# Attention heads with TensorE in steps of two key tiles, exponentials scaled from a register, and the normalisation moved to ScalarE and GpSimd

## The chip, the cores and the metric

The kernel runs on one core of a Trainium2 chip. The metric is the device time of one execution in microseconds (us). The engines are called PE (TensorE), ACT (ScalarE), DVE (VectorE), POOL (GpSimd) and SP (SyncE, which here only issues DMAs).

## The reference

The input x is [8, 1024, 256]. Two layers run one after the other, each with a residual or sum and a layer norm. The first is a selective scan; the change does not touch it. The second, cut to what matters:

```python
qkv = (x @ W_qkv + b_qkv).reshape(B, S, 3, H, hd)        # 16 heads of 16 columns, S = 1024
attn = jnp.einsum('bqhd,bkhd->bhqk', q, k) / jnp.sqrt(hd)
attn = jax.nn.softmax(attn, axis=-1)
attn_out = jnp.einsum('bhqk,bkhd->bqhd', attn, v).reshape(B, S, D)
...                                                       # gate: softmax, best 2 of 8 experts
moe_out = jnp.einsum('bsef,bse->bsf', expert_out, combine)
return attn_out + moe_out
```

## The kernel before, in words

`mamba_phase` runs the first layer for all 8 batches, then `attention_phase` the second. All order in them is written out by hand: each engine has its own instruction stream and waits on counting semaphores. In the attention phase each batch has a stretch of experts (the gate, 30 of 32 expert products, and the row maxima of heads 0 and 1) and a stretch of 16 heads.

One head takes these steps, `h` being the head and `kt` one of 8 tiles of 128 keys:

- **Maxima, two heads ahead.** PE's `scores` (L1308) multiplies a tile of 128 queries with 512 keys, twice for each tile, into one of two pairs of PSUM banks (0 and 1, or 2 and 3). DVE's `take_max` (L1689) takes the row maxima of the pair. The second-oldest reduction must be done before a pair is written again.
- **The maxima become rows.** POOL splits them (`split_max`, L1259 to L1264), PE turns them (`turn_max`, L1339), ACT copies them to `m_rows` (`take_max`, L1588) and SP sends them into `q_st` with four DMAs, so that the turned scores come out of PE with the maximum already subtracted.
- **Turned scores and exponentials.** PE's `scores_t` (L1347) writes [128 keys, 512 queries] into one bank, two halves for each tile. ACT's `exp_unit` (L1575) turns each into probabilities in SBUF, with `scale=e_scale[:, h:h + 1]`, a column in SBUF that holds the same value on each partition.
- **Weighing.** PE's `weigh_v` (L1362) multiplies a tile's probabilities with the head's values and a column of ones, four tiles later (`LAG = 4`), in four column groups of the array, each of fp32 data. It accumulates in bank 6.
- **Turning and normalising.** ACT's `take_o` (L1582) copies bank 6 to `o_sb`, PE's `turn_o` (L1377) turns it (the "turned sums": for each query 16 sums and the row sum), and DVE's `normalise` (L1698, L1700) takes the reciprocal and multiplies into `att`.

Three PSUM banks (4, 5 and 7) form a ring for everything that PE writes besides: each half of `scores_t`, the turned maxima ("rows", after tile 3) and the turned sums ("sums", after tile 5). The order is a list, and before PE writes a bank, `ring_free` waits until the user three places earlier has been read:

```python
RING = (4, 5, 7)
for h in range(HEADS):
    for kt in range(TT):
        USERS += [("probs", h, 2 * kt), ("probs", h, 2 * kt + 1)]
        if kt == 3 and h < HEADS - 1:
            USERS.append(("rows", h + 1, 0))
        if kt == 5 and h:
            USERS.append(("sums", h - 1, 0))
n = SLOT[user] - len(RING)
```

PE's `step` goes through the 8 tiles of a head: two halves of `scores_t`, each followed by one half of `scores` for the head two ahead, then one `weigh_v`. Heads 14 and 15 have no `scores`; in their place they turn the next batch's x (`turn_x`, L1385) and project its q and k (`qk_proj`, L1397), listed in `front`, and DVE reads those from the same pairs of banks. ACT's `take_max` stands after the first half of tile 4.

Of the kernel before, what the change touches and what calls it, by code (L numbers as in the profile page):

```python
# [982 lines left out]
def attention_phase(nc, d):  # L983
    with ExitStack() as ctx:
# [65 lines left out]
        o_sb = sb("o_sb", [P, T // QUARTERS])  # L1050
        r_sum = sb("r_sum", [P, 2, QUARTERS, 1])
        att = sb("att", [P, TT, H])
# [12 lines left out]
        s_qsum = sem("qk_column_sums")  # L1065
        s_qr = sem("qk_scale_chain")
        s_bt = sem("qk_bias_turned")
        s_bc = sem("qk_bias_column_taken")
# [50 lines left out]
        s_rc = sem("row_sum_inverted")  # L1119
        s_nm = sem("head_normalised")  # L1120
        s_at = sem("attention_added")
        s_lns = sem("ln2_step")
# [32 lines left out]
        def ring_bank(user):  # L1155

            return RING[SLOT[user] % 3] if user in SLOT else 7

        block = ctx.enter_context(nc.Block())
# [82 lines left out]
        def _(pool):  # L1242
            pool.sem_inc(s_pv, TT)
            pool.sem_inc(s_pa, 4)
            pool.memset(ones[:, :], 1.0)
# [20 lines left out]
            for b in range(NB):  # L1266
# [17 lines left out]
                def take_v_head(h, first, last):  # L1284
                    pool.wait_ge(s_pv, (b * HEADS + h) * TT + last)
                    pool.tensor_copy(v_h[:, first:last, 0:HD], v_all[:, first:last, h * HD:(h + 1) * HD]).then_inc(s_vh, 1)  # L1286

                for h in range(HEADS):
                    if h < HEADS - 1:
                        split_max(b, h + 1)  # L1290
                    take_v_head(h, 0, 5)
                    take_v_head(h, 5, TT)
                    if h == 0:
                        add_scaled(LAST // 2)

        @block.tensor
        def _(pe):
# [5 lines left out]
            def scores(b, h, qt, half):  # L1303
# [6 lines left out]
                if half == 0:  # L1310
                    mm.then_inc(s_sc, 1)

            def ring_free(b, user):


                n = SLOT[user] - len(RING)
                if n == -3:
                    used(b, LAST - 3)
                elif n == -2:
                    used(b, LAST - 2)  # L1320
                elif n == -1:
                    pe.wait_ge(s_mr, b * HEADS + 2)
                else:
                    kind, h, i = USERS[n]
                    if kind == "probs":
                        pe.wait_ge(s_p, (b * HEADS + h) * (2 * TT) + i + 3)
                    elif kind == "rows":
                        pe.wait_ge(s_mr, b * HEADS + h + 2)
                    else:
                        pe.wait_ge(s_nm, b * HEADS + h + 2)  # L1330

            def turn_max(b, h):

                if h:
                    ring_free(b, ("rows", h, 0))
                else:
                    pe.wait_ge(s_nm, b * HEADS + 1)
                pe.wait_ge(s_mp, (b * HEADS + h + 1) * 2)
# [27 lines left out]
            def turn_o(b, h):  # L1366
# [6 lines left out]
                else:  # L1373
                    pe.wait_ge(s_nm, g + 1)
                    pe.wait_ge(s_p, (g + 1) * (2 * TT) + 2)
# [37 lines left out]
            def step(b, h, before, ahead, front):  # L1413


                turned = ahead or h == HEADS - PRE
                for kt in range(TT):
                    for half in range(2):
                        scores_t(b, h, kt, half)
                        if ahead:  # L1420
                            scores(b, h + PRE, kt, 1 - half)
                    if before and kt < LAG:
                        weigh_v(b, h - 1, TT - LAG + kt)
                    if h == 0 and kt in (0, 2):
                        expert(b, LAST + kt // 2)
                    if kt >= LAG:
                        weigh_v(b, h, kt - LAG)
                    if turned and kt == 3:
                        turn_max(b, h + 1)
                    if before and kt == 5:  # L1430
                        turn_o(b, h - 1)
                    for work, args in front.get(kt, ()):
                        work(b + 1, *args)

# [33 lines left out]
            def experts(b):  # L1468
                for t in range(4, TT):
                    v_proj(b, t)  # L1470
                for t in range(TT):
                    for e2 in range(E // 2):
# [3 lines left out]
                        if u == 3:  # L1476
                            pe.wait_ge(s_nm, b * HEADS + 1)
                        if u == 4:
# [65 lines left out]
        def _(act):  # L1544
            act.sem_inc(s_p, 2)
            act.sem_inc(s_mr, 1)
            act.sem_inc(s_o, 1)
            act.preload_act_table(ACT.Ln)
            act.wait_ge(s_const, CONSTS)
# [21 lines left out]
            def exp_unit(b, h, kt, half):  # L1571
# [3 lines left out]
                act.activation(probs[:, kt, half * HALF:(half + 1) * HALF], ps[:, ring_bank(("probs", h, 2 * kt + half)), :], ACT.Exp,  # L1575
                               scale=e_scale[:, h:h + 1]).then_inc(s_p, 1)

            def take_o(b, h):
                g = b * HEADS + h
                act.wait_ge(s_pv, g * TT + 2 * TT)  # L1580
                act.wait_ge(s_ot, g + 1)
                act.activation(o_sb[:, :], ps[:, 6, 0:T // QUARTERS], ACT.Copy).then_inc(s_o, 1)  # L1582

            def take_max(b, h):
# [15 lines left out]
            def step(b, h, before, turned):  # L1600
                for kt in range(TT):
                    for half in range(2):
# [5 lines left out]
                        if turned and kt == 4 and half == 0:  # L1608
                            take_max(b, h + 1)

            def heads(b):
# [3 lines left out]
                step(b, HEADS - 1, True, False)  # L1615
                take_o(b, HEADS - 1)

            def inv_std(b):
# [15 lines left out]
            def experts(b, late):  # L1634
# [5 lines left out]
                for u in range(1, LAST, 2):  # L1640
# [20 lines left out]
        def _(dve):  # L1661
            dve.sem_inc(s_mx, 2)
            dve.sem_inc(s_ot, 1)
            dve.sem_inc(s_nm, 1)
            dve.wait_ge(s_wq, 16 * 3)
# [24 lines left out]

            def normalise(b, h):
                g = b * HEADS + h
                o = ps[:, ring_bank(("sums", h, 0)), 0:2 * P].rearrange("p (i j c) -> p i j c", i=2, c=VC)
                to = att[:, :, h * HD:(h + 1) * HD].rearrange("p (j i) c -> p i j c", i=2)
                if h == 0:
                    dve.wait_ge(s_done, (b + 1) * 16)
                dve.wait_ge(s_ot, g + 2)
                dve.reciprocal(r_sum[:, :, :, :], o[:, :, :, HD:HD + 1]).then_inc(s_rc, 1)  # L1698
                dve.wait_ge(s_rc, g + 1)
                dve.tensor_tensor(to, o[:, :, :, 0:HD], r_sum[:, :, :, :].broadcast_to([P, 2, QUARTERS, HD]),  # L1700
                                  ALU.mult).then_inc(s_nm, 1)

# [13 lines left out]
            def step(b, h, before):  # L1716
                for qt in range(TT):
# [3 lines left out]
                    if qt == 6 and not before:  # L1721
                        join(b, TT - 1)
                    if qt == 5 and before:
                        normalise(b, h - 1)

            def heads(b, more):
# [7 lines left out]
                normalise(b, HEADS - 3)  # L1734
                if more:
                    for mt in (1, 2, 3):
                        split_qk(b + 1, mt)
                normalise(b, HEADS - 2)
                if more:
                    for t in range(4):  # L1740
                        take_v(b + 1, t)
                normalise(b, HEADS - 1)
            def add_experts(b, first, last):
# [153 lines left out]
            dve.wait_ge(s_qs, 16)  # L1897
            dve.tensor_scalar(e_scale[:, :], e_scale[:, :], HD ** -0.5 / Q_UP ** 2, None, ALU.mult)
            dve.wait_ge(s_w, WEIGHTS)
# [102 lines left out]
```

## Time and profile before

| what | us |
|---|---|
| median of 3 runs | 3707.38 (3702.57 to 3711.19) |
| span of the profiled execution, first to last instruction | 3704.9 |
| scan layer, start to about | 1860 |
| heads of the first batch, first exponential to the end of head 15's exponentials | 1903.67 to about 2075.7 |
| experts between the heads of the first and the second batch | 2075.68 to 2135.09 |

The profile shows one execution. Busy time of an engine is the time in which its records run; PE's records are longer than the time until the next one can start, because matmuls are pipelined, so starts are read rather than lengths. A wait is named by the instruction that waits and the one that released it.

### The profile page before, as it was taken

Reading aid. Unit: us, or ns where it says so; the run is one execution under the profiler, and the core shown is the slowest. Engines: PE = TensorE matmul, PEld = TensorE weight load, DVE = VectorE, ACT = ScalarE, POOL = GpSimd, SP = SyncE. Lnnn points to the kernel's source line nnn. Section 1 sums busy time; section 2 is a strip of 40 time slices with the busy share of each in tenths; the row PEclk is TensorE's granted clock in tenths of the full one; section 3 lists DMA queues with packets and bytes.
Section 4 is the critical chain, followed back from the end, with each engine's and each line's share of the span. In section 5 each row is a group of like instructions: output and inputs, shape, how many; then the busy total and the mean of one; then the engine's idle time right before and its main releaser. Section 6 shows DMA issues by size and latency. Waiting matters only on the chain.

```text
span 3704.9 us, 119843 instructions
## 1 busy us (share of the span) xinstructions
PE 3461.2 (93%) x52062; PEld 1579.2 (43%) x52062; DVE 3253.8 (88%) x3103; ACT 2586.1 (70%) x3896; POOL 1784.5 (48%) x1563
## 2 busy tenths in 40 slices
PE   6999999999999999999599999999999999999997
PEld 3545555555545545555332323324233242332422
DVE  6899989989988998998699797997979979799796
ACT  4665757666565766656359597695976959769598
POOL 5787878878887887878231210312103121031210
PEclk8999999999999999999799999999999999999999
DMA  4444535444444444435350602406024060250600
GB/s 116 127 126 109 147 101 137 122 127 123 108 136 109 135 115 124 127 99 143 86 79 2 92 25 36 80 2 92 25 38 78 2 92 25 36 80 2 92 13 13
DMA packets 145232, 307.76 MB, mean 83 GB/s; under 512 B 24484, under 2 KB 64068, under 8 KB 144452
## 3 DMA queue, kind: packets, MB, share of 16 engines
q1 hardware_dynamic: 144708, 300.10, 35.7%
q8 instruction: 411, 6.73, 0.8%
q14 instruction: 113, 0.93, 0.1%
HBM read 230.68 MB, written 35.13 MB: 72 GB/s over the span
## 4 chain that ended last, share of the span: by engine, by line
PE 17%; ACT 12%; issue 11%; DVE 10%; DMA 0%; ACTq 0%; SPq 0%; DVEq 0%; POOL 0%
ACT probs L1575 12%; PE ps L1362 6%; PE ps L1347 4%; DVE neg_max L1689 3%; PE ps L1397 2%; PE ps L1464 2%; PE ps L1377 1%; PE ps L1409 1%; DVE acc L1841 1%; PE ps L1308 1%; DVE att L1748 1%; DVE acc L1829 1%; DVE acc L1774 1%; DVE x1T L1671 1%; DVE x1T L1669 1%
## 5 line engine op out<-in xcount | busy, mean ns | idle before, releaser
L353 POOL TENSOR_TENSOR z<-z,c_rep 128x1024 f32<-128x1024 f32 x512 | 1412.9, 2771 | 333.8 <-DVE z L891 325.4
L1575 ACT ACTIVATE probs<-ps,e_scale 128x512 f32<-128x512 f32 x2048 | 1242.4, 702 | 113.4 <-PE ps L1347 111.0
L891 DVE TENSOR_TENSOR_SCAN z<-dA,ps 128x1024 f32<-128x1024 f32 x512 | 1157.9, 2278 | 135.2 <-PE ps L411 90.0
L1689 DVE TENSOR_REDUCE neg_max<-ps 128x1 f32<-128x1024 f32 x1024 | 1187.4, 1216 | 42.4 <-PE ps L1308 41.4
L729 ACT ACTIVATE dA<-rep,a_rep 128x1024 f32<-128x1024 f32 x512 | 565.7, 1142 | 222.4 <-DVE z L891 219.2
L411 PEld LDWEIGHTS ps<-diag,u_t 64*64 64x64 f32 x32768 | 532.2, 135 | 391.7 <-issue 391.4
L1347 PE MATMUL ps<-q_st,k_st 50*128 50x512 f16 x2048 | 631.8, 383 | 32.1 <-ACT probs L1575 28.6
L411 PE MATMUL ps<-diag,u_t 64*64 64x64 f32 x32768 | 599.5, 222 | 61.8 <-DVE z L891 42.6
L1362 PE MATMUL ps<-probs,v_h 128*32 128x256 f32 x8192 | 647.7, 390 | 0.6 <-ACT o_sb L1582 0.6
L1308 PE MATMUL ps<-k_st,q_st 48*128 48x512 f16 x2048 | 598.9, 383 | 7.8 <-DVE neg_max L1689 6.9
L430 PE MATMUL ps<-z,eye 128*64 128x512 f32 x2048 | 507.1, 616 | 0.9 <-issue 0.9
L1276 POOL TENSOR_TENSOR x_in<-x_in,sq_e 128x256 f32<-128x256 f32 x256 | 192.6, 752 | 408.1 <-ACT sq_e L1596 394.7
L1464 PE MATMUL ps<-w_e,x1T 128*128 128x512 f16 x1536 | 358.8, 386 | 17.3 <-DVE acc L1841 14.9
L1347 PEld LDWEIGHTS ps<-q_st,k_st 50*128 50x128 f16 x2048 | 161.6, 93 | 469.5 <-ACT probs L1575 196.7
L1259 POOL TENSOR_SCALAR m_rest<-neg_max 128x8 f32<-128x8 f32 x128 | 31.2, 244 | 666.8 <-DVE neg_max L1689 666.8
L1362 PEld LDWEIGHTS ps<-probs,v_h 128*32 128x32 f32 x8192 | 167.5, 108 | 315.2 <-issue 214.0
L1286 POOL COPY v_h<-v_all 128x80 f32<-128x80 f32 (+1 forms) x256 | 60.4, 238 | 437.4 <-PE ps L1362 437.4
L1596 ACT ACTIVATE sq_e<-ps,comb_s 128x256 f32<-128x256 f32 x256 | 106.6, 471 | 224.8 <-PE ps L1464 169.1
L1464 PEld LDWEIGHTS ps<-w_e,x1T 128*128 128x128 f16 x1536 | 145.2, 99 | 212.3 <-DVE acc L1841 28.8
L430 PEld LDWEIGHTS ps<-z,eye 128*64 128x64 f32 x2048 | 126.5, 138 | 225.6 <-issue 190.3
L1308 PEld LDWEIGHTS ps<-k_st,q_st 48*128 48x128 f16 x2048 | 152.7, 93 | 46.1 <-issue 23.6
L367 PE MATMUL ps<-xT,w_res 128*128 128x512 f32 x256 | 127.0, 618 | 0.0
(190 smaller groups left out, 3096.4 us busy)
## 6 DMA issues: line engine op xcount, KB each, us to landing
c_rep<-c_scratch SPq DMA_DIRECT2D x512, 256.0 KB, 4.0
rep<-delta SPq DMA_DIRECT2D x128, 256.0 KB, 4.4
q_st<-qk_halves SPq DMA_DIRECT2D x192, 128.0 KB, 10.0
k_st<-qk_halves SPq DMA_DIRECT2D x192, 128.0 KB, 10.6
qk_halves<-qk_parts SPq DMA_DIRECT2D x32, 512.0 KB, 10.7
x_nat<-in_x SPq DMA_DIRECT2D x9, 1024.0 KB, 7.9
x_rows<-x_nat SPq DMA_DIRECT2D x9, 1024.0 KB, 7.0
xT<-in_xT SPq DMA_DIRECT2D x8, 1024.0 KB, 7.3
```

The lines of the kernel that those rows point to most:

```text
L353: pool.tensor_tensor(z[:, k % ZR, :], z[:, k % ZR, :], c_rep[:, slot, :], ALU.mult).then_inc(s_zc, 1)
L411: mm = pe.matmul(ps[q * QD:(q + 1) * QD, 2 + 2 * (k % 2) + r, i * TB:(i + 1) * TB], u_t[rows, i, m * P + j * QD:m * P + (j + 1) * QD], dia ...
L430: mm = pe.matmul(ps[j * QD:(j + 1) * QD, half, :], eye[:, :], z[:, (grp * QN + j) % ZR, half * HALF:(half + 1) * HALF], start=False, stop= ...
L729: act.activation(dA[:, k % AR, :], rep[:, slot, :], ACT.Exp, scale=a_rep[:, m, j, g:g + 1]).then_inc(s_da, 1)
L891: dve.tensor_tensor_scan(z[:, k % ZR, :], dA[:, k % AR, :], pair(1 + k % 2), 0.0, ALU.mult, ALU.add).then_inc(s_z, 1)
L1276: pool.tensor_tensor(to, to, scaled[:, i % 2, e, :], ALU.add).then_inc(s_pa, 1)
L1308: mm = pe.matmul(ps[:, 2 * (qt % 2) + half, :], head(q_st, half, QR, h, qt * P, P), head(k_st, half, QR, h, half * HALF, HALF), start=True ...
L1347: pe.matmul(ps[:, ring_bank(("probs", h, 2 * kt + half)), :], head(k_st, half, QM, h, kt * P, P), head(q_st, half, QM, h, half * HALF, HAL ...
L1362: mm = pe.matmul(ps[VC * j:VC * (j + 1), 6, 0:n], v_h[:, kt, :], probs[:, kt, j * n:(j + 1) * n], start=(kt == 0), stop=(kt == TT - 1), sk ...
L1464: mm = pe.matmul(ps[:, EBANK[u], :], x1T[:, x, k, t * P:(t + 1) * P], w_e[:, w, k, e2 * 2 * H:(e2 + 1) * 2 * H], start=(i == 0), stop=(i = ...
L1575: act.activation(probs[:, kt, half * HALF:(half + 1) * HALF], ps[:, ring_bank(("probs", h, 2 * kt + half)), :], ACT.Exp, scale=e_scale[:, ...
L1689: dve.tensor_reduce(neg_max[:, h % 2, qt:qt + 1], pair(qt % 2), AX.X, ALU.max, negate=True).then_inc(s_mx, 1)
```

## The change

Four edits, all in `attention_phase`. The scan layer stays as it is, and so do `RING`, `USERS` and `ring_free`'s rule of three places.

- PE's `step` goes in pairs of tiles: four halves of `scores_t` (each with its half of `scores`), then two tiles of `weigh_v`, then what stood after either tile.
- ACT loads the 16 values of `e_scale` into registers once, and `exp_unit` takes its scale from the register.
- The turned sums are copied from PSUM to SBUF by ACT (`take_sums`, after the first half of tile 6), which frees the bank. DVE takes the reciprocal from SBUF (`invert_sums`, after the maximum of query tile 7, where `normalise` stood after tile 5), and POOL multiplies.
- The waits of PE on `s_nm` (normalised) become waits on `s_on` (sums copied).

```diff
-                for kt in range(TT):
-                    for half in range(2):
-                        scores_t(b, h, kt, half)
-                        if ahead:
-                            scores(b, h + PRE, kt, 1 - half)
-                    if before and kt < LAG:
-                        weigh_v(b, h - 1, TT - LAG + kt)
-                    if h == 0 and kt in (0, 2):
-                        expert(b, LAST + kt // 2)
-                    if kt >= LAG:
-                        weigh_v(b, h, kt - LAG)
-                    if turned and kt == 3:
+                for first in range(0, TT, 2):
+                    tiles = (first, first + 1)
+                    for kt in tiles:
+                        for half in range(2):
+                            scores_t(b, h, kt, half)
+                            if ahead:
+                                scores(b, h + PRE, kt, 1 - half)
+                    for kt in tiles:
+                        if before and kt < LAG:
+                            weigh_v(b, h - 1, TT - LAG + kt)
+                        if kt >= LAG:
+                            weigh_v(b, h, kt - LAG)
+                    if h == 0 and first < LAG:
+                        expert(b, LAST + first // 2)
+                    if turned and first == 2:
                         turn_max(b, h + 1)
-                    if before and kt == 5:
+                    if before and first == 4:
                         turn_o(b, h - 1)
...
+            def sums_read(b, h):
+                pe.wait_ge(s_on, b * HEADS + h + 2)
...
-                               scale=e_scale[:, h:h + 1]).then_inc(s_p, 1)
+                               scale=head_scale[h]).then_inc(s_p, 1)
...
+            def take_sums(b, h):
+                g = b * HEADS + h
+                act.wait_ge(s_ot, g + 2)
+                act.wait_ge(s_nm, g)
+                act.activation(o_nat[:, h % 2, :, :, :], turned_sums(h)[:, :, :, 0:HD + 1], ACT.Copy).then_inc(s_on, 1)
...
+                        if before and kt == 6 and half == 0:
+                            take_sums(b, h - 1)
...
+            act.wait_ge(s_hsc, 1)
+            act.load(head_scale, e_scale[0:1, :].bitcast(mybir.dt.int32))
...
-            def normalise(b, h):
+            def invert_sums(b, h):
                 g = b * HEADS + h
...
+                dve.wait_ge(s_nm, g)
+                dve.wait_ge(s_on, g + 2)
+                dve.reciprocal(r_sum[:, h % 2, :, :, :], o_nat[:, h % 2, :, :, HD:HD + 1]).then_inc(s_rc, 1)
...
-                    if qt == 5 and before:
-                        normalise(b, h - 1)
+                    if qt == 7 and before:
+                        invert_sums(b, h - 1)
...
+                def normalise(h):
...
+                    pool.wait_ge(s_rc, g + 2)
+                    pool.tensor_tensor(to, o_nat[:, h % 2, :, :, 0:HD],
+                                       r_sum[:, h % 2, :, :, :].broadcast_to([P, 2, QUARTERS, HD]), ALU.mult).then_inc(s_nm, 1)
```

In POOL's loop over the heads `normalise(h - 1)` stands last, behind `split_max(h + 1)` and both copies of the head's values, and so ahead of the next `split_max`.

## Rows read from the trace of the kernel before

**Rows 1.** The page's first line.

```profile
span 3704.9 us, 119843 instructions
```

**Rows 2.** Busy time of each engine in three stretches, PE's clock, DMA share.

```profile
1903.67:2075.68 172.01, 166.72 (x1592) 51.84 (x1596) 152.68 (x160) 156.73 (x288) 21.63 (x96) 1.00 0.08 20
2075.68:2135.09 59.41, 55.85 (x318) 25.21 (x310) 53.02 (x105) 23.86 (x56) 21.84 (x32) 0.97 0.84 115
2157.80:2247.28 89.48, 87.79 (x893) 26.24 (x891) 86.14 (x91) 87.58 (x163) 10.89 (x54) 1.00 0.01 2
```

**Rows 3.** Groups of instructions, the nine heads of 2157.80 to 2247.28.

```profile
L1575 ACT ACTIVATE probs<-ps,e_scale 128x512 f32<-128x512 f32 x145 | 87.5, 704 | 1.9 <-PE ps L1347 1.9
```

**Rows 4.** Waits of the same nine heads: total us, times, longest.

```profile
PE ps L1347 <- ACT probs L1575: 1.7, 9, 0.2
```

**Rows 5.** Timeline of ACT in the heads: start, us, what, count.

```profile
2199.85 2.46 ACT L1575 ACTIVATE probs<-ps,e_scale 128x512 f32<-128x512 f32 x4
...
2205.20 7.05 ACT L1575 ACTIVATE probs<-ps,e_scale 128x512 f32<-128x512 f32 x12 [0.21 <-PE ps L1347]
2212.08 0.45 ACT L1582 ACTIVATE o_sb<-ps 128x256 f32<-128x256 f32 x1
...
2212.91 0.25 ACT L1588 ACTIVATE m_rows<-ps 16x128 f16<-16x128 f32 x1
```

**Rows 6.** Timeline of PE in the heads.

```profile
2202.36 0.39 PE L1347 MATMUL ps<-q_st,k_st 50*128 50x512 f16 x1 [0.19 <-ACT probs L1575]
...
2204.41 0.44 PE L1377 MATMUL ps<-ident,o_sb 128*128 128x128 f32 x2
2204.78 0.39 PE L1347 MATMUL ps<-q_st,k_st 50*128 50x512 f16 x1
...
2205.94 0.39 PE L1347 MATMUL ps<-q_st,k_st 50*128 50x512 f16 x1
...
2206.17 0.38 PE L1347 MATMUL ps<-q_st,k_st 50*128 50x512 f16 x1
2206.47 0.64 PE L1362 MATMUL ps<-probs,v_h 128*32 128x256 f32 x8
2207.05 0.39 PE L1347 MATMUL ps<-q_st,k_st 50*128 50x512 f16 x1
...
2211.48 0.28 PE L1339 MATMUL ps<-ident,m_parts 128*16 128x128 f32 x1
2211.73 0.39 PE L1347 MATMUL ps<-q_st,k_st 50*128 50x512 f16 x1
```

**Rows 7.** Timeline of PE in heads 14 and 15 of the first batch.

```profile
2046.23 1.06 PE L1385 MATMUL ps<-ident,x_in 128*128 128x128 f32 x8
...
2052.26 1.47 PE L1397 MATMUL ps<-x1T,w_qk 128*128 128x512 f16 x6 [0.79 <-DVE x1T L1671]
...
2064.26 0.39 PE L1347 MATMUL ps<-q_st,k_st 50*128 50x512 f16 x2
...
2075.25 2.37 PE L1362 MATMUL ps<-probs,v_h 128*32 128x256 f32 x40
```

**Rows 8.** Timeline of ACT in head 15 of the first batch.

```profile
2064.68 1.27 ACT L1575 ACTIVATE probs<-ps,e_scale 128x512 f32<-128x512 f32 x2 [1.03 <-PE ps L1347]
...
2070.43 0.38 ACT L1582 ACTIVATE o_sb<-ps 128x256 f32<-128x256 f32 x1
```

**Rows 9.** Copies by ACT in the scan layer: ns min/median/max.

```profile
L678 ACT ACTIVATE sp_e<-ps x14: 1024/1026/1027, 186.2 to 1522.4; 128x1024 f32<-128x1024 f32 x14
...
L679 ACT ACTIVATE hs<-ps,w_conv x21: 1103/1108/1110, 187.1 to 1523.3; 128x1024 f32<-128x1024 f32 x21
```

**Rows 10.** Timeline of DVE in the heads.

```profile
2205.12 0.20 DVE L1698 RECIPROCAL r_sum<-ps 128x8 f32<-128x8 f32 x1
...
2205.56 6.87 DVE L1689 TENSOR_REDUCE neg_max<-ps 128x1 f32<-128x1024 f32 x6
```

**Rows 11.** POOL's additions of 256 columns: ns min/median/max.

```profile
L1276 POOL TENSOR_TENSOR x_in<-x_in,sq_e x256: 721/727/1207, 1863.1 to 3528.9; 128x256 f32<-128x256 f32 x128
```

**Rows 12.** A stretch of experts in which PE's granted clock fell.

```profile
2110.00:2120.00 10.00, 8.09 (x33) 2.75 (x32) 8.82 (x20) 6.24 (x12) 2.90 (x5) 0.83 1.07 122
```

More of the change, by code:

```diff
@@ L1050, in attention_phase @@
         o_sb = sb("o_sb", [P, T // QUARTERS])
-        r_sum = sb("r_sum", [P, 2, QUARTERS, 1])
+        r_sum = sb("r_sum", [P, 2, 2, QUARTERS, 1])
+        o_nat = sb("o_nat", [P, 2, 2, QUARTERS, HD + 1])
         att = sb("att", [P, TT, H])
@@ L1066, in attention_phase @@
         s_qr = sem("qk_scale_chain")
+        s_hsc = sem("head_scales_ready")
         s_bt = sem("qk_bias_turned")
@@ L1120, in attention_phase @@
         s_nm = sem("head_normalised")
+        s_on = sem("turned_sums_taken")
         s_at = sem("attention_added")
@@ L1157, in ring_bank, with turned_sums @@
             return RING[SLOT[user] % 3] if user in SLOT else 7
+        def turned_sums(h):
+            return ps[:, ring_bank(("sums", h, 0)), 0:2 * P].rearrange("p (i j c) -> p i j c", i=2, c=VC)
         block = ctx.enter_context(nc.Block())
@@ L1243, in _ @@
             pool.sem_inc(s_pv, TT)
+            pool.sem_inc(s_nm, 1)
             pool.sem_inc(s_pa, 4)
@@ L1286, in take_v_head @@
                     pool.tensor_copy(v_h[:, first:last, 0:HD], v_all[:, first:last, h * HD:(h + 1) * HD]).then_inc(s_vh, 1)
+                def normalise(h):
+                    g = b * HEADS + h
+                    to = att[:, :, h * HD:(h + 1) * HD].rearrange("p (j i) c -> p i j c", i=2)
+                    if h == 0:
+                        pool.wait_ge(s_done, (b + 1) * 16)
+                    pool.wait_ge(s_rc, g + 2)
+                    pool.tensor_tensor(to, o_nat[:, h % 2, :, :, 0:HD],
+                                       r_sum[:, h % 2, :, :, :].broadcast_to([P, 2, QUARTERS, HD]), ALU.mult).then_inc(s_nm, 1)
                 for h in range(HEADS):
@@ L1294, in _ @@
                         add_scaled(LAST // 2)
+                    else:
+                        normalise(h - 1)
+                normalise(HEADS - 1)
         @block.tensor
@@ L1329, in ring_free @@
                     else:
-                        pe.wait_ge(s_nm, b * HEADS + h + 2)
+                        sums_read(b, h)
             def turn_max(b, h):
@@ L1336, in turn_max @@
                 else:
-                    pe.wait_ge(s_nm, b * HEADS + 1)
+                    sums_read(b, -1)
                 pe.wait_ge(s_mp, (b * HEADS + h + 1) * 2)
@@ L1373, in turn_o @@
                 else:
-                    pe.wait_ge(s_nm, g + 1)
+                    sums_read(b, h - 1)
                     pe.wait_ge(s_p, (g + 1) * (2 * TT) + 2)
@@ L1416, in step @@
                 turned = ahead or h == HEADS - PRE
-                for kt in range(TT):
-                    for half in range(2):
-                        scores_t(b, h, kt, half)
-                        if ahead:
-                            scores(b, h + PRE, kt, 1 - half)
-                    if before and kt < LAG:
-                        weigh_v(b, h - 1, TT - LAG + kt)
-                    if h == 0 and kt in (0, 2):
-                        expert(b, LAST + kt // 2)
-                    if kt >= LAG:
-                        weigh_v(b, h, kt - LAG)
-                    if turned and kt == 3:
+                for first in range(0, TT, 2):
[13 more added lines that the diff above has]
+                    if turned and first == 2:
                         turn_max(b, h + 1)
-                    if before and kt == 5:
+                    if before and first == 4:
                         turn_o(b, h - 1)
-                    for work, args in front.get(kt, ()):
-                        work(b + 1, *args)
+                    for kt in tiles:
+                        for work, args in front.get(kt, ()):
+                            work(b + 1, *args)
             def heads(b, more):
@@ L1476, in experts @@
                         if u == 3:
-                            pe.wait_ge(s_nm, b * HEADS + 1)
+                            sums_read(b, -1)
                         if u == 4:
@@ L1547, in _ @@
             act.sem_inc(s_o, 1)
+            act.sem_inc(s_on, 1)
+            head_scale = [act.alloc_register(f"head_scale{h}") for h in range(HEADS)]
             act.preload_act_table(ACT.Ln)
@@ L1616, in heads @@
                 take_o(b, HEADS - 1)
+                take_sums(b, HEADS - 1)
             def inv_std(b):
@@ L1663, in _ @@
             dve.sem_inc(s_ot, 1)
-            dve.sem_inc(s_nm, 1)
+            dve.sem_inc(s_rc, 1)
             dve.wait_ge(s_wq, 16 * 3)
@@ L1689, in take_max @@
                 dve.tensor_reduce(neg_max[:, h % 2, qt:qt + 1], pair(qt % 2), AX.X, ALU.max, negate=True).then_inc(s_mx, 1)
-            def normalise(b, h):
+            def invert_sums(b, h):
                 g = b * HEADS + h
[L1693 to L1701, printed above, removed]
+                dve.wait_ge(s_nm, g)
+                dve.wait_ge(s_on, g + 2)
+                dve.reciprocal(r_sum[:, h % 2, :, :, :], o_nat[:, h % 2, :, :, HD:HD + 1]).then_inc(s_rc, 1)
             def add_last_expert(b):
@@ L1733, in heads @@
                     split_qk(b + 1, 0)
-                normalise(b, HEADS - 3)
+                invert_sums(b, HEADS - 3)
                 if more:
@@ L1737, in heads @@
                         split_qk(b + 1, mt)
-                normalise(b, HEADS - 2)
+                invert_sums(b, HEADS - 2)
                 if more:
@@ L1741, in heads @@
                         take_v(b + 1, t)
-                normalise(b, HEADS - 1)
+                invert_sums(b, HEADS - 1)
             def add_experts(b, first, last):
@@ L1897, in _ @@
             dve.wait_ge(s_qs, 16)
-            dve.tensor_scalar(e_scale[:, :], e_scale[:, :], HD ** -0.5 / Q_UP ** 2, None, ALU.mult)
+            dve.tensor_scalar(e_scale[:, :], e_scale[:, :], HD ** -0.5 / Q_UP ** 2, None, ALU.mult).then_inc(s_hsc, 1)
             dve.wait_ge(s_w, WEIGHTS)
```

1 line of the change is left out of this document (added).

## The prediction

> **What bounds the kernel now.** I read the windows first, to find the stretches that the change touches. Eight stretches of heads, some 172 us each, hold all of it; the experts between them (59 us) and the scan layer do not change [rows 2]. Inside a batch nine heads take 89.48 us, 9.94 each, with PE busy 87.79, ACT 87.58, DVE 86.14 and POOL 10.89 [rows 2]: three engines are nearly full, so the busy shares name no bound. The waits do no better: ACT idles 1.9 us in nine heads, and PE's matmuls wait 1.7 us for exponentials [rows 3, 4]. So the reader has to look at the timelines, and ask how much slack each loop has.
>
> ACT: twelve exponentials in a row take 7.05 us; without the last one's own 0.69 that is 0.58 from start to start [rows 5]. Sixteen make 9.28, the copy of the sums adds some 0.27 and that of the maxima 0.16: 9.7 of 9.94. DVE: six reductions take 6.87, so 1.13 apart; eight are 9.04, and the normalisation takes 0.44 (2205.12 to 2205.56) [rows 10]: 9.5. PE: a tile is 0.23 from the first half to the second, 0.30 until the weighing begins, 0.58 until the next tile, together 1.11; eight are 8.9, the turned maxima 0.25 and the turned sums 0.37 [rows 6]: 9.5. All are within 5% of the period, and what joins them is the ring of three banks.
>
> What must be seen is a latency. With ACT idle, an exponential starts 0.42 after the start of its `scores_t` (2064.26 to 2064.68) and runs 0.69 [rows 7, 8]. PE goes on 0.05 after the end of the exponential that it waited for (four of them end at 2202.31, PE starts at 2202.36) [rows 5, 6]. So a bank is free again 1.16 after its `scores_t` began. Before, the write three places later in an ordinary tile is the second half of the next tile, due at 1.11 + 0.23 = 1.34. The answer is in time, and PE hardly waits.
>
> **The change part by part.**
>
> *Steps of two tiles.* Removed: a change between the two ways of using the array for each second tile. Ten groups of four weighing matmuls in a row take 2.37 us, 0.22 apart [rows 7], so a second tile behind the first costs 0.44 and not 0.58. For the scores, the second tile's first half can follow at 0.45 after the first tile's. Natural starts of the four halves are 0, 0.22, 0.44 and 0.66; weighing begins 0.31 later and takes 0.58 + 0.44 = 1.02, which I round to 1.01 from the finer starts. That is 1.98 for two tiles in place of 2.22, and 8.5 us for a head with both turnings.
>
> Added: a wait. The fourth half goes to the bank of the first. It can't start before 0.42 + the exponential + 0.05. Queued behind it are its half of `scores`, for which DVE waits, both weighings, and the next step's first half, for which ACT waits. Nothing covers it: PE runs in order, and ACT has not started that exponential sooner because its input was not there.
>
> *The scale from a register.* A column operand has a price that the trace shows: the same copy of 1024 columns takes 1.108 us with a column for its scale and 1.026 without [rows 9], 0.08 less. No row shows a scale from a register. Its bounds are the price of no operand (exponential 0.61, 0.49 from start to start) and that of a column (0.69 and 0.58), and I take the first, as it reads no tensor; the range keeps both. The Trainium skill (ScalarE: Activation LUTs, What ACT_TABLE_LOAD costs) says that each column pointer adds about 93 ns to an ACTIVATE with immediates. By that the exponential would be an estimated 0.60 and a step of two tiles 0.01 shorter, which changes nothing. The load into 16 registers happens once, while ACT has nothing to do before the first gate; I cost it at 0, at most some us.
>
> With 0.61 the fourth half starts at 0.42 + 0.61 + 0.05 = 1.08, 0.42 later than its natural 0.66. A plain step is 1.08 + 0.31 + 1.01 = 2.40, against 2.22 before. The saving of 0.24 is more than spent.
>
> *The four steps of a head.* First: 2.40. Second, with the turned maxima at its end: 2.65. Third: the third half (tile 5) follows the "rows" user, so it waits until ACT has copied the maxima, which stands behind the first exponential: 0.42 + 0.49 + 0.25 [rows 5] + 0.05 = 1.21; the fourth starts at 1.43, weighing and turned sums follow: 1.43 + 0.31 + 1.01 + 0.37 = 3.12. Fourth: the third half (tile 7) follows the "sums" user and waits for `take_sums`, behind the first exponential again. That copy of 136 columns lies between 0.25 (128 columns) and 0.38 (256) [rows 5, 8]; I take 0.26. 0.42 + 0.49 + 0.26 + 0.05 = 1.22, then 0.22 + 0.31 + 1.01: 2.76. Together 10.93 for a head, 0.99 more than 9.94. ACT's own work falls to about 16 x 0.49 + 0.27 + 0.16 + 0.17 = 8.4 and DVE's to about 9.04 + 0.2, so both idle.
>
> *The normalisation.* DVE loses the multiplication from PSUM and keeps the reciprocal (0.20 [rows 10]), no longer in its tight place. POOL gets 128 columns, at most the 0.73 of 256 [rows 11], and is busy 10.89 of 89.48. It stands ahead of the next `split_max`, whose result PE wants at the end of the second step, some 4 us after DVE's last reduction; about 1 us of reciprocal and product goes in there, so I cost it at 0. If that cover were gone, each us late would cost a us at `turn_max`.
>
> *Heads 14 and 15* have no `scores`, so their natural fourth half is due at 0.22 and the wait is longer. In head 14 the first `turn_x` began 1.00 after the head's first half, now 2.40; `qk_proj` waits on DVE for what hangs on it (6.03 from `turn_x` to 2052.26 [rows 7]), so +1.4. Its third and fourth steps lose about 1.2 each and gain 0.25: +1.9. Head 15: two steps lose 0.86 - 0.25, and the other two about 0.15 each: +1.5. So +4.8 in a batch with a next one. Head 0, with an expert product in each of its first two steps, waits on ACT, DVE and the ring in both orders; by hand its length comes out unchanged, with 1 us either way.
>
> *Sum.* 13 heads x 8 batches x 0.99 = 103; 7 x 4.8 = 34; the last batch's heads 14 and 15, 2; the end of the kernel, where the normalisation now crosses two more engines, about 1. In all 140 on the span of 3704.9 [rows 1]: 3845, or 3847 against the median, which lies 2.5 above the span.
>
> **The rivals.**
>
> *The register costs what the column does* (0.15). Steps become 2.48, 2.73, 3.21 and 2.85: 11.27, so +1.33 a head: 138 + 38 + 4 = 180, 3887. For it: no row has a register as scale.
>
> *The copies hide* (0.08). If the maxima and the sums were copied before the third half is due, each head would have four waits of 0.42 and no more: 8.5 + 1.7 = 10.2, +0.25 a head, 26 + some 20 in heads 14 and 15: 3753. Against it: both copies stand behind an exponential that starts 0.42 after PE's first half.
>
> *Faster: DVE becomes the bound* (0.07). If PE's fourth half found its bank free, steps would be 1.98 and PE's head 8.5; ACT 8.4; DVE would set 9.04 + 0.2 = 9.2, 0.7 less: 104 x 0.7 and some 8 elsewhere give 3624. It decides where the waits of a head add to less than 9.94 - 8.5 = 1.4; I count 2.4. One step's answer would have to come 0.25 sooner.
>
> *PE's clock falls* (0.05). It was 1.00 (2.4 GHz) in the heads. Ten us in which PE was busy 8.09 held a fall to the lower level (1.2 GHz), mean 0.83 [rows 12], and the new waits leave PE idle 2.4 of 10.9 us. If it fell in each head for some 3 us, about 1.5 us would be lost in each: 128 x 1.5 = 190 more, 4037. The Trainium skill (TensorE: Matmul & The Clock Gate, A second HAM failure mode: psum-queue depth-cycling) names such short idle gaps between groups of matmuls, from PSUM banks in rotation, as a cause of an oscillating clock. By the rows the heads have so far no fall at all, and PE's longest gap would be near 0.8.
>
> **How the numbers follow.** The forecast has 0.65 with its own range of 3815 to 3875 (the step's latency 0.03 off, heads 0, 14 and 15 off by half). Adding the dearer register and part of the hidden copies gives 3790 to 3900. About 0.2% is what a measurement of this kernel can tell from no change. Slower 0.92, same 0.01, faster 0.07.
>
> **What would show it.** In the profile after: 10.9 us from head to head; steps of two tiles with starts of `scores_t` at 0, 0.22, 0.44 and about 1.08; PE waiting on exponentials four times a head, once on the copy of the maxima and once on that of the sums; ACT idle more than 2 us a head; exponentials of 0.61; weighing of two tiles in about 1.0; POOL's product not waited for. The prediction is wrong if the fourth half starts near 0.66, or if exponentials in rows stay 0.58 apart (then the first rival).

## The result, and the profile after

The changed kernel takes 3850.09 us (median of 4 runs, 3849.31 to 3854.9), the kernel before 3704.98 in the runs beside it: a ratio of 1.0398, with a 95% interval of 1.0383 to 1.0412. It is slower by 145 us; 3847 was forecast. The profiled execution has a span of 3848.1, 143.2 above the one before.

Where the time went is read from the first exponential of each head to that of the next (medians over the batches, us):

| stretch | before | after | forecast difference | measured |
|---|---|---|---|---|
| head 0 | 12.73 | 13.88 | 0 | 1.15 |
| heads 2 to 13, each | 9.94 | 10.93 | 0.99 | 0.99 |
| head 14, with a next batch | 16.69 | 19.33 | 3.3 | 2.64 |
| head 15, its own 16 exponentials | 13.56 | 14.69 | 1.5 | 1.13 |

Summed over all batches, heads 2 to 13 make 94 of the 143 us, head 1 adds 9, head 0 11, head 14 20.5 and head 15 8. The experts between the heads are 5 longer in all, and what stands ahead of the first exponential is 5 shorter (1898.80 instead of 1903.67). The change leaves that part almost as it was, and it ends between 1893.98 and 1904.08 in the kernels of this document.

The windows of the changed kernel first, over nine heads (us of each engine's busy time in the order PE, its weight loads, DVE, ACT, POOL, then PE's clock). They answer to the third row of [rows 2]:

```profile
2185.10:2283.44 98.34, 84.77 (x893) 28.87 (x892) 87.21 (x82) 82.37 (x171) 14.67 (x63) 1.00 0.01 2
```

The same work stands in 98.34 us instead of 89.48, PE's clock is full, and no engine is fuller than 89%. So no capacity sets this time. The groups of the same stretch, by line (busy, mean ns, then idle time before and who ended it), answer to [rows 3]:

```profile
L1730 DVE TENSOR_REDUCE neg_max<-ps 128x1 f32<-128x1024 f32 x72 | 86.2, 1222 | 11.1 <-PE ps L1328 10.9
L1605 ACT ACTIVATE probs<-ps 128x512 f32<-128x512 f32 x144 | 77.9, 598 | 15.6 <-PE ps L1371 14.5
...
L1371 PE MATMUL ps<-q_st,k_st 50*128 50x512 f16 x145 | 44.0, 382 | 13.6 <-ACT o_nat L1618 5.8 <-ACT m_rows L1624 5.5 <-ACT probs L1605 2.2
```

The exponential is now 598 ns instead of 704, and `e_scale` is gone from its operands. ACT and DVE wait for PE, and PE waits for ACT: a loop, in which each is idle in turn. Its length is read from PE's timeline over one head, which answers to [rows 6] (`scores_t` is L1371 now, `scores` L1328, weighing L1386, the turned maxima L1363, the turned sums L1401):

```profile
2219.86 0.39 PE L1371 MATMUL ps<-q_st,k_st 50*128 50x512 f16 x1
2219.86 0.60 PE L1328 MATMUL ps<-k_st,q_st 48*128 48x512 f16 x2
2220.09 0.59 PE L1371 MATMUL ps<-q_st,k_st 50*128 50x512 f16 x2
2220.62 0.39 PE L1328 MATMUL ps<-k_st,q_st 48*128 48x512 f16 x1
2220.93 0.39 PE L1371 MATMUL ps<-q_st,k_st 50*128 50x512 f16 x1
2220.94 0.39 PE L1328 MATMUL ps<-k_st,q_st 48*128 48x512 f16 x1
2221.25 1.07 PE L1386 MATMUL ps<-probs,v_h 128*32 128x256 f32 x16
2222.25 0.28 PE L1363 MATMUL ps<-ident,m_parts 128*16 128x128 f32 x1
2222.46 0.39 PE L1371 MATMUL ps<-q_st,k_st 50*128 50x512 f16 x1
...
2223.68 0.39 PE L1371 MATMUL ps<-q_st,k_st 50*128 50x512 f16 x1 [0.61 <-ACT m_rows L1624]
...
2224.22 1.07 PE L1386 MATMUL ps<-probs,v_h 128*32 128x256 f32 x16
2225.22 0.44 PE L1401 MATMUL ps<-ident,o_sb 128*128 128x128 f32 x2
2225.59 0.39 PE L1371 MATMUL ps<-q_st,k_st 50*128 50x512 f16 x1
...
2226.84 0.39 PE L1371 MATMUL ps<-q_st,k_st 50*128 50x512 f16 x1 [0.64 <-ACT o_nat L1618]
...
2228.38 0.39 PE L1371 MATMUL ps<-q_st,k_st 50*128 50x512 f16 x1
...
2229.46 0.39 PE L1371 MATMUL ps<-q_st,k_st 50*128 50x512 f16 x1 [0.25 <-ACT probs L1605]
...
2230.78 0.39 PE L1371 MATMUL ps<-q_st,k_st 50*128 50x512 f16 x1
```

The reader finds four steps, and counts each from the start of its first half. From 2219.86 the second: its fourth half starts 1.07 after the first, and the step takes 2.60. From 2222.46 the third: the third half waits until 1.22 for the copied maxima, 3.13. From 2225.59 the fourth: the third half waits until 1.25 for the copied sums, 2.79. From 2228.38 the first step of the next head: fourth half at 1.08, 2.40. Together 10.92. ACT's side of the third and fourth step:

```profile
2222.89 0.60 ACT L1605 ACTIVATE probs<-ps 128x512 f32<-128x512 f32 x1
2223.38 0.25 ACT L1624 ACTIVATE m_rows<-ps 16x128 f16<-16x128 f32 x1
...
2226.02 0.60 ACT L1605 ACTIVATE probs<-ps 128x512 f32<-128x512 f32 x1 [0.82 <-PE ps L1371]
2226.51 0.28 ACT L1618 ACTIVATE o_nat<-ps 128x136 f32<-128x136 f32 x1
```

ACT starts 0.43 after PE's first half, takes the copy 0.49 later, and PE goes on 0.05 after the copy's end at 2223.63 and at 2226.79.

### The profile page after: what moved, and what is told of

The parts are those of the page before. It is cut to its first block, busy times and chain, and to the rows that moved or that the text cites. A ratio compares the mean times of both kernels' runs of the same rounds, so it can differ in the third digit from the quotient of the medians.

```text
span 3848.1 us, 120230 instructions
## 1 busy us (share of the span) xinstructions
PE 3418.2 (89%) x52062; PEld 1615.9 (42%) x52062; DVE 3261.7 (85%) x2975; ACT 2498.9 (65%) x4024; POOL 1837.6 (48%) x1691
## 4 chain that ended last, share of the span: by engine, by line
PE 33%; DVE 10%; issue 5%; ACT 4%; ACTq 0%; DMA 0%; DVEq 0%; POOL 0%; SPq 0%; POOLq 0%
PE ps L1386 13%; PE ps L1371 9%; DVE neg_max L1730 3%; PE ps L1328 3%; ACT probs L1605 2%; PE ps L1492 2%; PE ps L1421 2%; PE ps L1401 1%; PE ps L1433 1%; ACT o_nat L1618 1%; DVE acc L1876 1%; ACT m_rows L1624 1%; DVE att L1783 1%; DVE acc L1864 1%; PE ps L1363 1%
## 5 line engine op out<-in xcount | busy, mean ns | idle before, releaser
L1730 DVE TENSOR_REDUCE neg_max<-ps 128x1 f32<-128x1024 f32 x1024 | 1221.6, 1220 | 143.3 <-PE ps L1328 140.4
L1605 ACT ACTIVATE probs<-ps 128x512 f32<-128x512 f32 x2048 | 1106.4, 598 | 318.5 <-PE ps L1371 305.9
L1371 PE MATMUL ps<-q_st,k_st 50*128 50x512 f16 x2048 | 603.2, 383 | 203.9 <-ACT o_nat L1618 80.7
L1328 PE MATMUL ps<-k_st,q_st 48*128 48x512 f16 x2048 | 587.4, 383 | 22.4 <-DVE neg_max L1730 21.5
L1386 PE MATMUL ps<-probs,v_h 128*32 128x256 f32 x8192 | 545.7, 385 | 0.0
L1302 POOL TENSOR_TENSOR att<-o_nat,r_sum 128x128 f32<-128x128 f32 x128 | 51.4, 401 | 827.8 <-DVE r_sum L1736 827.8
L1371 PEld LDWEIGHTS ps<-q_st,k_st 50*128 50x128 f16 x2048 | 133.1, 94 | 573.0 <-ACT probs L1605 175.0
L1386 PEld LDWEIGHTS ps<-probs,v_h 128*32 128x32 f32 x8192 | 215.5, 109 | 248.2 <-ACT probs L1605 95.8
L1328 PEld LDWEIGHTS ps<-k_st,q_st 48*128 48x128 f16 x2048 | 122.9, 94 | 124.3 <-DVE neg_max L1730 91.2
```

The costliest lines, as they stand in the source:

```text
L1328: mm = pe.matmul(ps[:, 2 * (qt % 2) + half, :], head(q_st, half, QR, h, qt * P, P), head(k_st, half, QR, h, half * HALF, HALF), start=True ...
L1371: pe.matmul(ps[:, ring_bank(("probs", h, 2 * kt + half)), :], head(k_st, half, QM, h, kt * P, P), head(q_st, half, QM, h, half * HALF, HAL ...
L1386: mm = pe.matmul(ps[VC * j:VC * (j + 1), 6, 0:n], v_h[:, kt, :], probs[:, kt, j * n:(j + 1) * n], start=(kt == 0), stop=(kt == TT - 1), sk ...
L1730: dve.tensor_reduce(neg_max[:, h % 2, qt:qt + 1], pair(qt % 2), AX.X, ALU.max, negate=True).then_inc(s_mx, 1)
```

## The experiments

The theory is that of the prediction: a bank of the ring is free about 1.1 us after its write began, four halves in a row come back to it sooner, and ACT's two copies stand behind an exponential. The rivals are the moved normalisation, the register, and DVE as the bound. Head lengths below are medians of heads 2 to 13.

**Each part alone, and all but the steps.** The first kernel takes over the new `step` of PE and nothing else:

```diff
-                for kt in range(TT):
...
+                for first in range(0, TT, 2):
+                    tiles = (first, first + 1)
...
```

> The kernel before with steps of two tiles and nothing else of the change. Theory (the fourth half waits for the exponential of the first, the third and fourth steps also for the copies): with the exponential of 0.69 a plain step is 2.48, the second 2.73, the third, with the maxima copied behind the first exponential, 3.21, the fourth, whose sums DVE normalises early in it, 2.48: 10.9 us a head instead of 9.94, in all 3820 to 3860. Rival (the moved normalisation, across three engines, is what costs): steps alone save 0.24 a step, heads stay at 9.7 to 9.9 because ACT is nearly full, 3680 to 3710.

Measured: 3854.93 us, ratio 1.0391 (1.0374 to 1.0409), heads of 10.90. Its four steps take 2.49, 2.70, 3.22 and 2.49, where 2.48, 2.73, 3.21 and 2.48 were expected. The theory holds; the rival's 3710 is far off. The steps alone make the whole loss and a little more.

The second takes over the register alone:

```diff
-                               scale=e_scale[:, h:h + 1]).then_inc(s_p, 1)
+                               scale=head_scale[h]).then_inc(s_p, 1)
```

> The kernel before with the scale from a register and nothing else. Theory: exponentials take 0.60 and stand 0.48 apart, ACT's load falls from 9.7 to 8.3 a head, and then PE and DVE (9.5 each) bound it: heads of 9.5 to 9.65, in all 3655 to 3680. Rival (ACT never was the bound, so its speed is worth nothing): within 0.2% of before.

Measured: 3658.54, ratio 0.9872 (0.9855 to 0.9888), heads of 9.56. ACT was near enough to the bound that its speed is worth 0.38 a head.

The third moves the normalisation alone (`take_sums`, `invert_sums` and POOL's `normalise` of the change).

> The kernel before with the normalisation moved (sums copied by ACT, reciprocal from SBUF, product on POOL) and nothing else. Theory: ACT gets 0.16 more work in each head and is the fullest engine (9.9), and tile 7's first half waits some 0.2 for the copy: heads of 10.0 to 10.2, in all 3710 to 3735. Rival (the move is what made the changed kernel slower): near 3850.

Measured: 3716.74, ratio 1.0032 (1.0018 to 1.0045), heads of 10.12. The move by itself is a small loss.

The fourth is the changed kernel with the old loop of one tile a step.

> The changed kernel with the old order of PE, one tile a step, and both other parts. Theory: the fourth half's wait is gone, PE is at its natural 9.5 with some 0.1 each for the copies of maxima and sums that stand behind an exponential: heads of 9.6 to 9.8, in all 3670 to 3690. Rival (register or move costs by itself): 3800 or more.

Measured: 3672.35, ratio 0.9911 (0.9894 to 0.9927), heads of 9.70. The same two parts that stand in the slower kernel make a faster one without the steps, so the steps cost 178 us there.

**Is it the exponential's latency?** This is the changed kernel with the column again:

```diff
-                               scale=head_scale[h]).then_inc(s_p, 1)
+                               scale=e_scale[:, h:h + 1]).then_inc(s_p, 1)
```

> The changed kernel with the scale of the exponentials from the column again (0.69 each, 0.58 apart), all else as changed. Theory (the exponential's latency is in PE's loop once a step, and its spacing twice more a head): 4 x 0.09 less some rounding, 0.3 to 0.35 longer heads, 11.2 to 11.3, in all 3885 to 3900. Rival (PE is bound by its own work or by DVE; ACT idles over 2 us in a head and can take 1.5 us more): no change, 3850.

Measured: 3897.47, ratio 1.0519 (1.0499 to 1.0538), heads of 11.29, where the prediction's hand sum for a register as dear as the column was 11.27. ACT idles 15.6 us in nine heads of the changed kernel, and still 0.09 more in each exponential made each head 0.36 longer. A full engine is not what this kernel waits for; an answer is.

**Are the copies on the path?** In the changed kernel ACT makes both copies one exponential earlier:

```diff
-                        if turned and kt == 4 and half == 0:
+                        if turned and kt == 3 and half == 1:
                             take_max(b, h + 1)
-                        if before and kt == 6 and half == 0:
+                        if before and kt == 5 and half == 1:
                             take_sums(b, h - 1)
```

> The changed kernel with ACT's copies of the maxima and of the turned sums each moved one exponential earlier, ahead of the first exponential of the third and fourth step. Theory (two steps are longer because the third half waits for a copy that stands behind an exponential): the third step falls from 3.13 to 2.8 and the fourth from 2.79 to 2.4; the four waits of 0.42 for the exponential stay: heads of 10.2 to 10.3 instead of 10.93, in all 3765 to 3785. Rival (the copies were covered by the fourth half's wait anyway, or the copies now hold up the exponentials by as much): heads at 10.9, 3850.

Measured: 3768.3, ratio 1.0162 (1.0145 to 1.0179), heads of 10.17. PE's timeline of that kernel, around its fourth step and the next head's first:

```profile
2231.90 0.44 PE L1401 MATMUL ps<-ident,o_sb 128*128 128x128 f32 x2
2232.27 0.39 PE L1371 MATMUL ps<-q_st,k_st 50*128 50x512 f16 x1
...
2232.50 0.60 PE L1371 MATMUL ps<-q_st,k_st 50*128 50x512 f16 x2
...
2233.35 0.39 PE L1371 MATMUL ps<-q_st,k_st 50*128 50x512 f16 x1 [0.24 <-ACT probs L1605]
...
2234.67 0.39 PE L1371 MATMUL ps<-q_st,k_st 50*128 50x512 f16 x1
```

The third half no longer waits, and only the fourth does, at 1.08: the step is 2.40, as a plain one. The same edit without the steps of two (one tile a step, register, moved normalisation, copies first):

> One tile a step, the register, the moved normalisation, and ACT's two copies one exponential earlier. Theory: the small waits for the copies are gone and PE is at its natural 9.5 without steps of two: heads of 9.5 to 9.55, in all 3650 to 3662. Rival (DVE, with 9.2, or the copies' new place sets it): 3670 and more.

Measured: 3653.89, ratio 0.9859 (0.9837 to 0.9882), heads of 9.52, with PE busy in all of nine heads:

```profile
2160.00:2245.70 85.70, 85.70 (x893) 23.70 (x895) 83.44 (x82) 83.18 (x172) 14.23 (x63) 1.00 0.01 2
```

This is the fastest kernel here that takes the maxima over all keys, though the register alone, at 3658.54, is too close to tell them apart. It is at PE's natural 9.5. With both copies early, the moved normalisation has no cost that these totals show; no run has the maxima's copy early and the old normalisation, so a small one isn't ruled out.

This run and the one before it differ in the steps of two alone, and neither has a wait for a copy: heads of 10.17 against 9.52. Four waits of 0.42 less four savings of 0.24 are 0.72, against the 0.65 measured. So this pair shows the fourth half's wait, less the saving, without the copies. A ring of four banks, which would test that wait with PE's order unchanged, was not tried.

**Is DVE in it?** In the changed kernel DVE takes each maximum over half of the keys, and the other half is left out of it:

```diff
-                dve.tensor_reduce(neg_max[:, h % 2, qt:qt + 1], pair(qt % 2), AX.X, ALU.max, negate=True).then_inc(s_mx, 1)
+                dve.tensor_reduce(neg_max[:, h % 2, qt:qt + 1], pair(qt % 2)[:, 0:HALF], AX.X, ALU.max, negate=True).then_inc(s_mx, 1)
```

> The changed kernel with the maxima over 512 of the 1024 keys, the other 512 left out of them. Theory (its heads wait on exponentials and on ACT's copies, DVE idles 11 us in nine heads): heads stay at 10.93; only head 0 and the experts, which wait for maxima, may gain: 3825 to 3850. Rival (DVE's pairs set the steps of two): heads fall by 0.3 or more, 3815 or less.

Measured: 3816.38, ratio 1.0311 (1.029 to 1.033), with heads of 10.93, not changed by 0.01. The steps are the same ones, fourth half at 1.07 and third at 1.23:

```profile
2221.79 0.39 PE L1371 MATMUL ps<-q_st,k_st 50*128 50x512 f16 x1
...
2222.86 0.39 PE L1371 MATMUL ps<-q_st,k_st 50*128 50x512 f16 x1 [0.25 <-ACT probs L1605]
...
2224.39 0.39 PE L1371 MATMUL ps<-q_st,k_st 50*128 50x512 f16 x1
...
2225.62 0.39 PE L1371 MATMUL ps<-q_st,k_st 50*128 50x512 f16 x1 [0.61 <-ACT m_rows L1624]
```

So DVE has no part in heads 2 to 13. The total fell more than I had expected (3825 to 3850), in head 0 (13.88 to 12.53) and in the experts between the heads (59.6 to 55.7), both of which wait for maxima. Against that, head 14 became longer, from 19.33 to 20.82, in six of seven batches. DVE is not the reason: PE's granted clock was 0.92 on the mean in those six heads and 1.00 in the one that kept its 19.33.

```profile
2051.97:2071.30 19.33, 15.20 (x124) 6.63 (x123) 7.80 (x8) 9.15 (x20) 1.63 (x7) 1.00 0.07 28
2296.30:2317.12 20.82, 16.69 (x124) 6.88 (x123) 7.79 (x8) 9.15 (x19) 1.63 (x7) 0.92 0.07 27
```

**Can the changes of mode be saved without the wait?** PE's head goes in steps of 3, 3, 2, 3, 3 and 2 halves, with 1, 1, 2, 1, 1 and 2 tiles weighed behind them. ACT copies the maxima one exponential earlier; the turned sums come after tile 6, and their copy still stands behind an exponential, the first of tile 7:

```diff
...
+                for halves, weighed in ((3, 1), (3, 1), (2, 2), (3, 1), (3, 1), (2, 2)):
+                    at = n
+                    for n in range(at, at + halves):
+                        scores_t(b, h, n // 2, n % 2)
+                        if ahead:
+                            scores(b, h + PRE, n // 2, 1 - n % 2)
...
```

> As the kernel with the copies first, but PE's head goes in six steps of 3, 3, 2, 3, 3 and 2 halves with 1, 1, 2, 1, 1 and 2 tiles weighed behind them; the turned sums come after tile 6. No half stands three places behind one of its own step. Theory: no half waits for an exponential of its own step; PE's natural head is 4 x 1.32 + 2 x 1.53 + 0.62 = 9.0, ACT's 8.4, so DVE bounds it at 9.04 + 0.2: heads of 9.2 to 9.4, in all 3625 to 3655. Rival (any grouping of the halves costs more than it saves, since ACT and DVE get their work in bursts): 3700 or more.

Measured: 3694.47, ratio 0.997 (0.996 to 0.9981), heads of 9.88. My theory missed here: the gain is 12 us on the kernel before, not 50 to 80. DVE's timeline shows it nearly full, with two short waits in a head (at 2197.73 and 2202.57) and one reciprocal:

```profile
2197.28 0.19 DVE L1740 RECIPROCAL r_sum<-o_nat 128x8 f32<-128x8 f32 x1
2197.73 4.62 DVE L1734 TENSOR_REDUCE neg_max<-ps 128x1 f32<-128x1024 f32 x4 [0.26 <-PE ps L1328]
2202.57 4.67 DVE L1734 TENSOR_REDUCE neg_max<-ps 128x1 f32<-128x1024 f32 x4 [0.22 <-PE ps L1328]
2207.16 0.19 DVE L1740 RECIPROCAL r_sum<-o_nat 128x8 f32<-128x8 f32 x1
```

To part DVE's share from the ring's, the short maxima again:

> The six steps of three and two halves, but DVE takes each maximum over 512 of the 1024 keys; the other 512 are left out of it (any shift serves the softmax, the work for DVE is what changes). Theory (these steps lose because scores for the maxima come in bursts to a DVE that is nearly full, and PE's queue waits on it): heads fall from 9.88 to PE's natural 9.0, in all 3600 to 3625. Rival (PE's order itself costs, by the ring or by the changes between its two modes): heads stay above 9.6, 3675 or more.

Measured: 3622.42, ratio 0.978 (0.9763 to 0.9798); the total is in the range that the theory gave, but the heads are 9.55 and not 9.0. DVE's load explains 0.33 of the 0.88 by which the heads were longer than 9.0; 0.55 stay. PE's timeline of this kernel, around a second step of three halves:

```profile
2202.97 0.39 PE L1371 MATMUL ps<-q_st,k_st 50*128 50x512 f16 x1
...
2203.20 0.39 PE L1371 MATMUL ps<-q_st,k_st 50*128 50x512 f16 x1
...
2203.69 0.39 PE L1371 MATMUL ps<-q_st,k_st 50*128 50x512 f16 x1
...
2204.01 0.64 PE L1386 MATMUL ps<-probs,v_h 128*32 128x256 f32 x8
2204.58 0.39 PE L1371 MATMUL ps<-q_st,k_st 50*128 50x512 f16 x1
...
2206.33 0.39 PE L1371 MATMUL ps<-q_st,k_st 50*128 50x512 f16 x1
...
2206.56 0.67 PE L1371 MATMUL ps<-q_st,k_st 50*128 50x512 f16 x2
...
2207.74 0.39 PE L1371 MATMUL ps<-q_st,k_st 50*128 50x512 f16 x1
...
2207.96 0.81 PE L1371 MATMUL ps<-q_st,k_st 50*128 50x512 f16 x2
```

The third half starts at 0.72 instead of 0.44. Its bank is that of the third half of the step before, whose exponential stands behind two others: free at 0.42 + 0.49 + 0.49 + 0.60 + 0.05 = 2.05 after that step's start, while 1.33 + 0.44 = 1.77 is when PE is due. I had counted each half's answer as if ACT were free, and in a burst it is not. The rest of the 0.55 lies in two more third halves: that of the fourth step starts at 0.51 (2206.33 to 2206.84), 0.07 late, 0.05 behind the end of ACT's copy of the maxima, and that of the fifth at 0.65 (2207.74 to 2208.38), 0.20 late, 0.05 behind the third exponential of a row. So the starts account for all of the 0.55, each time by a bank that ACT's queue frees late; no run here changes that queue alone.

## Why the prediction was right

- **The wait of the fourth half** was forecast at 1.08 after the first, and a plain step at 2.40. Measured: 1.07 to 1.08 and 2.40. The latencies had been read from rows where an engine was idle [rows 7, 8], and they carried over unchanged to a kernel in another order. The steps alone, the column scale and the copies first each moved the heads by what this loop gives.
- **The two copies** were forecast at 1.21 and 1.22, the steps at 3.12 and 2.76. Measured: 1.22 and 1.25, 3.13 and 2.79. The copy of the sums was 0.28, not 0.26.
- **The second step** came to 2.60, not 2.65: the turned maxima took 0.21 (2222.25 to 2222.46) and not the 0.25 of [rows 6]. Such small errors cancelled in the sum of 10.93.
- **The register** was priced as no operand at all, 0.61 by the copies of [rows 9]. Measured: 0.598. The Trainium skill (ScalarE: Activation LUTs, What ACT_TABLE_LOAD costs) gave an estimated 0.60 by its 93 ns for each column pointer; the trace agrees with it by the medians of all exponentials, 688 and 597 ns, which are 91 apart; the means of nine heads, 704 and 598, are 106 apart.
- **The moved normalisation** was costed at 0 where it stands, and the waits bear this out: POOL's product of 0.40 is followed by `split_max`, and PE does not wait at the turned maxima (POOL's parts of them are ready at 2219.24, and PE turns them at 2222.25). Its copy is a different matter. It is what makes the fourth step 2.79; with the steps of two and the column scale, the move costs 0.39 a head (10.90 to 11.29), and alone 0.18 (9.94 to 10.12).
- **The signs** named ahead of the result came with two exceptions. PE waits for exponentials twice a head and not four times (in the third and fourth step the fourth half starts 0.23 behind the third, as the prediction's own sum has it), and ACT idles 15.6 us in nine heads, 1.7 a head and not over 2. PE's idle time is 13.6 in nine heads, 1.5 a head, and not the 2.4 of the rival on the clock: 2.4 is counted between starts, and the records of matmuls cover a part of it.
- **The total** is closer than some of its parts, and that is luck. Heads 1 to 13 came to 103 us, as forecast. Heads 14 and 15 came to 28 and not 36, head 0 to 11 and not 0, and the rest to 1, as forecast: an error of 8 one way and one of 11 the other leave 3.
- **Heads 14 and 15** were oversized, 3.3 and 1.5 against 2.64 and 1.13. The 1.4 of `qk_proj` was right (6.06 from `turn_x` to the projection, as before). The two steps after it were not: I put the fourth half 0.22 behind the third, as with `scores` between them. Without `scores` they start together (the row below, of the changed kernel's head 14), so 0.2 has to be taken from each of the steps that wait for a copy. That is 0.4 of the 0.7 in head 14 and 0.2 of the 0.4 in head 15; the remainder stays open.

```profile
2314.73 0.39 PE L1371 MATMUL ps<-q_st,k_st 50*128 50x512 f16 x2
2315.95 0.39 PE L1371 MATMUL ps<-q_st,k_st 50*128 50x512 f16 x2 [0.83 <-ACT m_rows L1624]
2316.27 1.07 PE L1386 MATMUL ps<-probs,v_h 128*32 128x256 f32 x16
```

And one row of head 0 of the second batch, PE's timeline of the changed kernel again:

```profile
2154.69 0.39 PE L1328 MATMUL ps<-k_st,q_st 48*128 48x512 f16 x2 [1.48 <-DVE neg_max L1730]
```

- **Head 0** was mis-sized: unchanged by hand, 1.15 in fact. The steps make it: head 0 is 14.17 with the steps alone, and 12.44 in the changed kernel without them. In its second step PE waits 1.48 for a maximum (the last row above). Argued from the code, DVE reaches that maximum late, because the next-to-last expert's sum is issued ahead of it and its product now stands behind four halves. With the short maxima head 0 falls by 1.35, which fits and does not prove it.
- **The rivals.** The dearer register fell with the 598 ns, the hidden copies with the two waits of 0.6, DVE as bound with the short maxima. The clock is the one rival that came true in part: priced at 190 us, it took about 4 in the heads. In heads 1 to 13 of every batch it stayed at 1.00, although PE was idle for 13.6 of 98.34 us in nine of them, in gaps of up to 0.64. The Trainium skill (TensorE: Matmul & The Clock Gate, A second HAM failure mode: psum-queue depth-cycling) tells of a kernel whose clock oscillated with short idle gaps between groups of matmuls; in these heads it did not. In head 0 of the first and the seventh batch and head 14 of the sixth it fell to its lower level (1.2 GHz) for a while, which no head of the kernel before did. These three heads took 14.51, 16.08 and 20.82 us where the other batches have 13.88 and 19.33. The windows of heads 14 and 0 of the changed kernel, each undisturbed in one batch and with the fall in the next:

```profile
3053.17:3072.50 19.33, 15.20 (x124) 6.63 (x123) 7.84 (x9) 9.15 (x19) 2.03 (x8) 1.00 0.07 28
3302.89:3323.71 20.82, 16.69 (x124) 6.87 (x123) 7.84 (x9) 9.15 (x19) 2.03 (x8) 0.92 0.07 27
3146.81:3160.69 13.88, 10.57 (x80) 3.40 (x81) 11.99 (x14) 9.42 (x21) 4.19 (x10) 1.00 0.13 46
3396.61:3412.69 16.08, 13.03 (x80) 3.73 (x81) 11.99 (x14) 9.54 (x20) 4.19 (x10) 0.79 0.11 38
```

Ahead of each fall stands a wait of PE of 1.47 to 1.49 us, but the same wait stands in these two heads of every batch, mostly without a fall. What decides it stays open.

## What to carry to other kernels

Where several engines are each within 5% of the period, look for the loop that joins them. For each buffer of a ring, add start to start of the consumer, its length and the wake-up, and set that beside the time at which the producer comes round again. Grouping work to save changes of mode makes the producer come round earlier. A group longer than the ring waits for an answer to its own work; here even groups as long as the ring still waited, up to 0.28 in a step. A copy that frees a buffer belongs ahead of the work that its engine could do later: moving two copies by one instruction was worth 80 us here with steps of two, and some 18 without.

## What the runs showed of the hardware

An exponential whose scale comes from a register takes 0.597 us instead of 0.688 for 512 columns (medians), 91 ns less than with a column. That is near the 82 ns by which the copies of [rows 9] with and without a column differ; no run has an exponential without a scale. The spacing falls as well, from 0.58 to 0.49. The two halves of a `scores_t` tile, which read partitions 0 to 49 and 64 to 113, start within 0.01 us of each other when nothing is put between (2314.73), and 0.23 apart with half of `scores` between. PE's wake-up after another engine's end was 0.05 in every place where it was read, whether the release came from an exponential or from a copy. In the changed kernel the granted clock fell only in heads 0 and 14, where PE waits 1.47 to 1.49 us at a stretch, and in three of those fifteen.
